# Attention over eight images: low parts of weights, image maxima and head 1's weight turns moved within the first pairs, and the last group worked by halves of its queries

## What was changed

- In the first image, VectorE makes the low parts of `a_c` of pair 2 between the two rows of low probabilities (`between_rows`) and not after the first join; the low parts of `m_w` for heads 2 and 3 are made together in `between_rows` of unit (1, 1, 1); the low part of `a_w` for head 1 goes ahead of the second low queries.
- Image maxima 2 and 3 leave unit (1, 1, 1); maxima 2, 3 and 7 are taken behind the first join of units (3, 0, 1), (2, 0, 1) and (2, 1, 1), and 6 moves to (2, 1, 1).
- In unit (0, 0, 1), ScalarE's second copy of the scores stands between the two exponentials of a row.
- TensorE turns head 1's weights ahead of head 0's product, and makes head 1's product in two halves around the turning of a column; ScalarE keeps head 1's weights after two of the four first tiles.
- The last group is weighed in two halves of its queries, each with accumulators and splits of its own, and the outputs of the first half stand ahead of the last weighing. The stores of the last tiles and new semaphores follow this order and are left out here.

```diff
--- before.py
+++ after.py
@@ -22,7 +22,9 @@
 FIRST_BANKS = (0, 3)
 PREV_BANKS = (0, 1, 6, 7)
-LAST_BANKS = (2, 3, 6, 7)
+LAST_Y_BANKS = ((2, 3), (4, 5))
+LAST_BANKS = (6, 7, 0, 1)
 TOP = 2.0 ** 14
 A_TOP = 2.0 ** 12
...
@@ -311,7 +315,7 @@
                     sp.wait_ge(m_split, HEADS)
                 else:
-                    sp.wait_ge(maxima_taken, 2 * (b - 2))
+                    sp.wait_ge(maxima_taken, {5: 4, 6: 7, 7: 9}[b])
                 sp.sem_inc(sp_begun, 1)
                 see_image(b)
...
@@ -386,11 +390,18 @@
             def a_product(bank, h):
                 weight_product(bank, w_turn[:, 0, h], w_turn[:, 1, h], a_made)
+            def product_rows(bank, left, right, c):
+                for s in range(CT):
+                    mm = pe.matmul(ps[:, bank, c * C:(c + 1) * C], left[:, s, c * P:(c + 1) * P],
+                                   right[:, s, :], start=(s == 0), stop=(s == CT - 1))
+                return mm
+            def half_product(bank, h, c):
+                return product_rows(bank, w_turn[:, 0, h], w_turn[:, 1, h], c)
             def weight_product(bank, left, right, done):
                 for c in range(CT):
-                    for s in range(CT):
-                        mm = pe.matmul(ps[:, bank, c * C:(c + 1) * C], left[:, s, c * P:(c + 1) * P],
-                                       right[:, s, :], start=(s == 0), stop=(s == CT - 1))
+                    mm = product_rows(bank, left, right, c)
                 mm.then_inc(done, 1)
             def turn_v(bank, h):
@@ -483,6 +494,18 @@
                 if c == CT - 1:
                     mm.then_inc(last_made, 1)
+            def last_weigh(part_, c):
+                for j in range(JT):
+                    n, i = j // 4, j % 4
+                    for l, r in parts():
+                        mm = pe.matmul(ps[:, LAST_Y_BANKS[part_][c], 0:2 * P],
+                                       x_nat[:, ((B - 1) % 2) * 4 + i, l, n * 2 + c, :],
+                                       probs_t[:, 1, r, j, part_ * 2 * P:(part_ + 1) * 2 * P],
+                                       start=(j == 0 and (l, r) == (0, 0)),
+                                       stop=(j == JT - 1 and (l, r) == (1, 0)))
+                mm.then_inc(ly_made, 1)
             def weigh(k, half_of, t, c):
                 return weigh_tiles(k, half_of, (2 * t, 2 * t + 1), c)
@@ -512,14 +535,16 @@
             turn_weights(4, 0, 0)
             turn_column(0, 6)
             turn_weights(5, 0, 1)
-            pe.wait_ge(w_kept_act, 2)
-            a_product(0, 0)
             pe.wait_ge(w_in[1], 16)
             turn_weights(1, 1, 0)
             turn_weights(2, 1, 1)
+            pe.wait_ge(w_kept_act, 2)
+            a_product(0, 0)
+            pe.wait_ge(w_kept_act, 4)
+            half_product(3, 1, 0)
             turn_column(1, 7)
-            pe.wait_ge(w_kept_act, 4)
-            a_product(3, 1)
+            half_product(3, 1, 1).then_inc(a_made, 1)
             pe.wait_ge(first_summed, 4)
             pe.wait_ge(a_scale_ready, 1)
@@ -743,22 +768,30 @@
                 for t in (2, 3):
                     mm = weigh(PAIRS - 1, 0, t, c)
                 mm.then_inc(y_made, 1)
             pe.wait_ge(summed, 4 * (2 * f - 1) + SUM["12"])
             pe.wait_ge(added, 1 + GT * (f - 2))
-            for c in range(CT):
-                pe.wait_ge(y_split, 2 * (f - 2) + c + 1)
-                for q in range(GT):
-                    last_out(q, PREV_BANKS[q], c)
+            pe.wait_ge(y_split, 2 * (f - 2) + 1)
+            for q in range(GT):
+                last_out(q, PREV_BANKS[q], 0)
             pe.wait_ge(probs_turned[0], 64 * f)
+            last_weigh(0, 0)
+            pe.wait_ge(y_split, 2 * (f - 2) + 2)
+            for q in range(GT):
+                last_out(q, PREV_BANKS[q], 1)
+            last_weigh(0, 1)
             pe.wait_ge(probs_turned[1], 64 * f)
-            for c in range(CT):
-                for t in range(GT):
-                    mm = weigh(PAIRS - 1, 1, t, c)
-                mm.then_inc(y_made, 1)
+            last_weigh(1, 0)
             pe.wait_ge(added, 1 + GT * (f - 1))
             for c in range(CT):
-                pe.wait_ge(y_split, 2 * (f - 1) + c + 1)
-                for q in range(GT):
+                pe.wait_ge(ly_split, c + 1)
+                for q in (0, 1):
+                    last_out(q, LAST_BANKS[q], c)
+            last_weigh(1, 1)
+            for c in range(CT):
+                pe.wait_ge(ly_split, CT + c + 1)
+                for q in (2, 3):
                     last_out(q, LAST_BANKS[q], c)
         @block.scalar
@@ -860,12 +893,14 @@
                     act.wait_ge(product_made, PRODUCT[after])
                 act.activation(part[:, slot, :], ps[:, U_BANK, :], ACT.Copy).then_inc(copied, 1)
-            def exps(n, half, u, row):
+            def exps(n, half, u, row, between=None):
                 q = u + 2 * row
                 act.wait_ge(exp_bias_ready, 2 * n + row + 1)
                 act.wait_ge(probs_turned[row], 32 * n)
                 act.activation(probs_n[:, row, 0, :], score[:, row, :], ACT.Exp, bias=exp_bias[:, row:row + 1],
                                scale=exp_scale[:, half:half + 1]).then_inc(probs_high, 1)
+                if between:
+                    copy(n + 1, *between)
                 act.activation(score[:, row, :], score[:, row, :], ACT.Exp, bias=exp_bias[:, row:row + 1],
                                scale=exp_scale[:, half:half + 1],
                                accum_out=row_sum[:, half, q:q + 1]).then_inc(probs_ready, 1)
@@ -873,10 +908,12 @@
             keep(0, 4, 0, 0)
             keep(1, 5, 0, 1)
             act.wait_ge(x0_scale_ready, 1)
-            for i in range(4):
-                first_tile(i)
+            first_tile(0)
+            first_tile(1)
             keep(2, 1, 1, 0)
             keep(3, 2, 1, 1)
+            first_tile(2)
+            first_tile(3)
             act.wait_ge(a_made, 1)
             act.wait_ge(spread_ready, 2)
@@ -921,11 +958,14 @@
                     keep_v(1, 7)
                 if not later and half and u == 0:
                     keep_m(1, 5)
+                early = at == (0, 0, 1)
                 if not first:
-                    exps(n - 1, 1 - half if u == 0 else half, 1 - u, 1)
+                    exps(n - 1, 1 - half if u == 0 else half, 1 - u, 1,
+                         ("u2", "6", 1, "12") if early else None)
                 if u == 0 and sevens:
                     q_run(f + 1, "u1")
-                copy(m, "u2", "6", 1, "12")
+                if not early:
+                    copy(m, "u2", "6", 1, "12")
                 if first:
                     keep_a(3, 4)
                 if not later and not half and u == 1:
@@ -957,7 +997,10 @@
                 if first_image and k == 1:
                     if not half and u == 0:
                         act.wait_ge(m_scale_ready, 1)
-                    m_part(2 * half + u)
+                    if not (half and u):
+                        m_part(2 * half + u)
+                    if half and not u:
+                        m_part(3)
                     if not half and u == 1:
                         a_part(3)
                 if at in split_in:
@@ -978,9 +1021,16 @@
             pair(PAIRS - 1, False, True)
             f = 2 * PAIRS
             exps(2 * f - 1, 1, 1, 1)
-            for g in (f - 2, f - 1):
+            for c in range(CT):
+                y_part(f - 2, c)
+            act.wait_ge(last_made, GT)
+            for part_ in range(2):
                 for c in range(CT):
-                    y_part(g, c)
+                    act.wait_ge(ly_made, 2 * part_ + c + 1)
+                    act.activation(y_t[:, 0, c, part_ * 2 * P:(part_ + 1) * 2 * P],
+                                   ps[:, LAST_Y_BANKS[part_][c], 0:2 * P], ACT.Copy,
+                                   scale=Y_DOWN).then_inc(ly_high, 1)
         @block.vector
         def _(dve):
@@ -1029,8 +1079,7 @@
             def image_max(b, part_):
-                if part_ == 0:
-                    dve.wait_ge(x_in[b], 16)
+                dve.wait_ge(x_in[b], 16)
                 i = 2 * (b - FIRST) + part_
                 return largest(half_max[:, i:i + 1], seen[b][:, part_ * (IMAGE // 2):(part_ + 1) * (IMAGE // 2)])
@@ -1234,14 +1283,21 @@
                 bias_of(n, half, 1, "12")
-            seen_in = {(1, 0, 1): (0,), (1, 1, 0): (1,), (1, 1, 1): (2, 3), (2, 0, 1): (4, 5), (2, 1, 0): (6,),
-                       (2, 1, 1): (7,), (3, 0, 0): (8,), (3, 0, 1): (9,), (3, 1, 0): (10,), (3, 1, 1): (11,)}
+            seen_in = {(1, 0, 1): (0,), (1, 1, 0): (1,), (2, 0, 1): (4, 5), (2, 1, 1): (6,), (3, 0, 0): (8,),
+                       (3, 0, 1): (9,), (3, 1, 0): (10,), (3, 1, 1): (11,)}
+            seen_late = {(2, 0, 1): 3, (2, 1, 1): 7, (3, 0, 1): 2}
             split_in = {(2, 0, 0): (2, 0), (2, 1, 0): (3, 1), (3, 0, 0): (0, 2), (3, 1, 0): (1, 3)}
```

(55 more changed lines are left out.)

## The computation

```python
xf = x.reshape(B, -1, C)                              # B = 8, 1024 tokens, C = 256
qkv = jnp.einsum('bnc,cd->bnd', xf, W_qkv).reshape(B, -1, h, 3 * C)      # h = 4
q, k, v = jnp.split(qkv, 3, axis=-1)
atten = jax.nn.softmax(jnp.einsum('bihd,bjhd->bijh', q, k) * C ** -0.5, axis=2)
res = jnp.einsum('bijh,bjhd->bihd', atten, v).reshape(B, -1, h * C)
res = jnp.einsum('bnd,dc->bnc', res, W_out) + b_out + xf
```

## Baseline

| what | us |
|---|---|
| time, median of 3 runs | 1608.43 (1608.28 to 1611.02) |
| the profiled execution: time / span | 1608.12 / 1606.0 |
| PE busy | 1590.0 (99%), 8754 matmuls |
| DVE, ACT, POOL busy | 1267.2, 1083.0, 505.5 |
| PE busy in 0 to 50 / 50 to 100 | 43.01 / 49.56 |
| PE busy in 100 to 150 / 150 to 200 | 47.12 / 48.80 |
| PE busy in 200 to 250 / 250 to 300 | 49.46 / 50.00 |
| PE busy in 1500 to 1550 / 1550 to 1606 | 50.00 / 52.10 of 56 |

### Profiler output for the unedited kernel

The page is one execution under the profiler, slowest core; times in us unless marked ns, Lnnn a source line. Parts: engine busy times, 40 slices in busy tenths (PEclk is TensorE's granted clock), DMA queues, the critical chain, the costliest instruction groups (busy, mean ns, idle before and its releaser), DMA issues. The chain is left out here.

```text
span 1606.0 us, 33814 instructions
## 1 busy us (share of the span) xinstructions
PE 1590.0 (99%) x8754; PEld 863.9 (54%) x8754; DVE 1267.2 (79%) x2645; ACT 1083.0 (67%) x1628; POOL 505.5 (31%) x592
## 2 busy tenths in 40 slices
PE   8999999999999999999999999999999999999999
PEld 6454555555555555555555555555555555555554
DVE  6898887878778877788778788787787787777774
ACT  6666766766766666666667667667667666666663
POOL 4275422443313432323433223333233433211010
PEclk9999999999999999999999999999999999999999
DMA  9557655565455564555645655555554554554544
GB/s 252 92 92 160 138 104 99 98 129 117 92 100 106 115 126 91 96 124 102 127 79 99 136 116 100 100 98 116 104 99 95 101 116 93 99 94 83 111 90 88
DMA packets 628291, 175.74 MB, mean 109 GB/s; under 512 B 604576, under 2 KB 627232, under 8 KB 628256
## 3 DMA queue, kind: packets, MB, share of 16 engines
q1 hardware_dynamic: 628256, 175.32, 54.6%
HBM read 16.91 MB, written 8.39 MB: 16 GB/s over the span
## 5 line engine op out<-in xcount | busy, mean ns | idle before, releaser
L497 PE MATMUL ps<-probs_t,x_nat 128*128 128x512 f16 x3072 | 733.8, 379 | 0.3 <-issue 0.3
L421 PE MATMUL ps<-x_turn,q_t 128*128 (+1 forms) x2688 | 643.7, 379 | 3.4 <-DVE q_t L1083 1.1
L497 PEld LDWEIGHTS ps<-probs_t,x_nat 128*128 (+1 forms) x3072 | 300.5, 98 | 324.5 <-issue 0.9
L1139 DVE TENSOR_TENSOR wqk<-score,wqk 128x1024 f16<-128x1024 f32 x256 | 362.0, 1417 | 141.0 <-ACT score L869 140.7
L421 PEld LDWEIGHTS ps<-x_turn,q_t 128*128 128x128 f16 x2688 | 261.8, 98 | 283.7 <-issue 2.5
L867 ACT ACTIVATE wqk<-score,exp_bias,exp_scale 128x1024 f16<-128x1024 f32 x256 | 316.4, 1236 | 133.0 <-DVE exp_bias L1201 132.9
L861 ACT ACTIVATE wqk<-ps 128x512 f32<-128x512 f32 x384 | 225.4, 587 | 245.8 <-PE ps L421 241.3
L869 ACT ACTIVATE score<-score,exp_bias,exp_scale 128x1024 f32<-128x1024 f32 x256 | 314.4, 1228 | 0.0
L1432 POOL TENSOR_TENSOR q_s<-q_s 128x256 f32<-128x256 f32 x63 | 46.5, 738 | 798.7 <-DVE q_s L1115 751.8
L1173 DVE CUSTOM_DVE_ANT_0 score<-wqk,ps 128x512 f32<-128x512 f32 x256 | 175.9, 687 | 116.6 <-ACT wqk L861 67.3
L1173 DVE CUSTOM_DVE_ANT_0 score<-wqk,ps,row_max 128x512 f32<-128x512 f32 x256 | 190.6, 744 | 22.7 <-DVE row_max L1173 20.3
(11 more groups left out here) (133 smaller groups left out, 975.8 us busy)
## 6 DMA issues: line engine op xcount, KB each, us to landing
probs_t<-wqk SPq DMA_TRANSPOSE x512, 3.1
x_res<-in_x_dram SPq DMA_DIRECT2D x7, 1024.0 KB, 5.9
out_dram<-x_res SPq DMA_DIRECT2D x7, 1024.0 KB, 4.6
wv<-in_x_dram SPq DMA_DIRECT2D x4, 1024.0 KB, 5.8
wqk<-in_L_conv_W_qkv_dram SPq DMA_DIRECT2D x4, 512.0 KB, 7.1
x_res<-in_x_dram SPq DMA_DIRECT2D x2, 512.0 KB, 4.1
wv<-in_L_conv_W_qkv_dram SPq DMA_DIRECT2D x2, 512.0 KB, 5.1
wo<-in_L_conv_W_out_dram SPq DMA_DIRECT2D x1, 1024.0 KB, 7.9
```

What stands on the lines that cost most here:

```text
L421: mm = pe.matmul(ps[:, bank, :], q_t[:, half, l, left, u * P:(u + 1) * P], x_blocks(k, g, r, n, c), start=(begin and (l, r) == (0, 0)), st ...
L497: mm = pe.matmul(ps[:, Y_BANK + c, :], lhs, probs_t[:, half_of, r, j, :], start=(j == 0 and (l, r) == (0, 0)), stop=(j == JT - 1 and (l, r ...
L1139: dve.tensor_tensor(probs_n[:, row, 1, :], score[:, row, :], probs_n[:, row, 0, :], ALU.subtract).then_inc(probs_split, 1)
```

## A guess before measuring

The prediction took TensorE as the bound, with only its waits in the first pairs and the last group's drain open to change: 2.0 + 0.8 + 0.5 + 0.4 = 3.7 us, 1608.4 to 1604.7 us, range 1602.9 to 1607.2.

## Timing with the edit

New time over old: 0.9965, so close to no change.

The changed kernel takes 1603.29 us (median of 11 runs, 1602.79 to 1605.74) against 1609.93 us (median of 11 runs of the kernel before beside them, 1608.03 to 1613.22): a ratio of 0.9965 over all these runs (the two medians alone give 0.9959), with a 95% interval of 0.9956 to 0.9974, so faster by 0.35%. There the change is worth 5.1 us (median 1603.1 of 6 runs against 1608.2 of 14 runs of the kernel before that ran beside the experiments).

A forecast was written before the change was run, and what follows sets the result against it.

The forecast's parts named there:

- the low part of a_w: First pairs: moving it ahead of the low queries shortens TensorE's 1.3 us wait; 0.5 us taken.
- what lies behind the last addition: End of the kernel: no gain named there; the tail as a whole was said to trade evenly, 0.
- That TensorE sets the end: Whole kernel: TensorE is busy 1590.0 of 1606.0 us, so only first-pair waits and the last group's drain can change.
- The low parts of a_c: First pairs: two TensorE waits, 1.5 and 1.2 us; made earlier, with two image maxima moved, 2.0 of 2.7 us gained.
- the wait for row_max: First pairs: 0.8 us wait from VectorE's work ending that unit, where a low part of m_w leaves; 0.8 us gained.
- the join of q_s: First pairs: next bound once a_c is early, about 0.7 us earlier; itself sooner as two image maxima leave.
- The forecast delay: First pairs: ScalarE's copy between two exponentials delays the row's low part, joins and low queries by some tenths.
- Turning head 1's weights earlier in the opening: Opening: turning them inside the 0.7 us wait for probs_t gains about 0.4 us, as a_product then starts later.
- The last group: Tail: 96 short matmuls at most 11.1 us against 10.52 for 48; additions and splits halve, output matmuls stand ahead: 0.
- The way to slower: First pairs and tail: maxima delay score banks 0.5 us each, late low queries, 96 matmuls at 0.12 us: about 1610; slower 0.08.

## Afterwards

### Why the prediction was right, and where it was not

The prediction gave 1604.7 us, 3.7 us less, in a range of 1602.9 to 1607.2; 1603.29 us were measured. Direction and main mechanism held, but three terms were mis-sized: the low part of a_w, that of a_c, and what lies behind the last addition. The main cause of the measured gain is VectorE's moves in the first pairs, which take TensorE's waits away: alone in the kernel before they gave 1604.15 us against 1608.2 at full clock, 4.0 of the 5.1 us. Against these 5.1 us the forecast was 1.4 short: 0.6 in the low part of a_w (one head's query and key weights, multiplied), 0.5 behind the last addition, the rest in small differences. Units are named (pair, half, unit) below, and gains are read from the starts of VectorE's joins of score blocks, set against the same joins of the kernel before.

- That TensorE sets the end, and that only its waits in the first pairs and the ends of the kernel can change, held: it is busy for 1589.5 us after and 1590.0 before, and from unit (3, 0, 0) of the first image on the difference stays at 4.2 us (4.3 at the last joins of the kernel).
- The low parts of a_c (combinations of a_w's quarters), moved to an earlier pause, were given 2.0 us together with the two image maxima that leave the unit ahead, and the wait for row_max that a low part of m_w causes in that unit was given 0.8: 2.8 in all. The joins show 2.9 from unit (1, 1, 0) to the fifth pair. The 0.8 was right: that wait is gone, and with the maxima and the low parts of m_w alone put back it returned with 0.83 us. The 2.0 was too much. That the join of q_s is the next bound, about 0.7 us earlier, held: putting a_c's low parts alone back cost 0.57 and 0.65 us at the two products. But the join itself hardly came sooner for TensorE, which waited 1.48 and 1.20 us at the two products before and 1.05 and 0.46 after, 1.2 us less in all. The sum fits by luck: the rest came from waits that it had not counted, 0.2 us for low queries and 0.3 at a weighing behind the load of image 4, and from pieces that the list of waits does not show.
- The moves do not add up singly. With a_c early and the unit ahead as before 0.20 of the 2.9 us were left, with the unit relieved and a_c late 1.56. In the first case the waits at the two products still fell, to 0.99 and 0.75 us, but the one for row_max was back, and TensorE waited 0.74 us at a weighing whose transposes were issued behind the load of image 4, which started at 120.27 us and not at 112.68.
- The step that failed was the low part of a_w. The prediction took 0.5 us from a wait of 1.3, because the ScalarE copy put between two exponentials would delay the joins and low queries. It measured 1.1 us: with that move alone undone the gain fell by 1.12 us. The copy does no harm and no good: the joins of its unit (0, 0, 1) kept their places within 0.02 us with it and without it. The forecast delay did come to the row's low part, which starts 0.48 us later for it (40.33 us in an opening 0.20 us earlier, against 40.05); but there it took 1.23 us and not 1.68, with the GpSimd operation that ran beside it before all but over, and so ended in its old place. The low queries wait in any case for GpSimd's copy of the queries (40.61 to 43.09 us) and start at 43.15. Before:

```profile
45.14 1.21 DVE L1126 TENSOR_TENSOR q_t<-q_s,q_t 128x1024 f16<-128x1024 f32 x1
...
46.27 0.74 DVE L1048 SCALAR_TENSOR_TENSOR a_w<-a_spare,cols,a_w 128x512 f16<-128x512 f32 x1
...
47.16 2.75 PE L436 MATMUL ps<-x_turn,a_w 128*128 128x512 f16 x12 [1.33 <-DVE a_w L1048]
```

After, the short operation that TensorE waits for goes first, and the long one, which is needed later, behind it:

```profile
44.94 0.74 DVE L1097 SCALAR_TENSOR_TENSOR a_w<-a_spare,cols,a_w 128x512 f16<-128x512 f32 x1
...
45.59 1.22 DVE L1175 TENSOR_TENSOR q_t<-q_s,q_t 128x1024 f16<-128x1024 f32 x1
...
45.83 2.75 PE L447 MATMUL ps<-x_turn,a_w 128*128 128x512 f16 x12 [0.19 <-DVE a_w L1097]
```

- Turning head 1's weights earlier in the opening was given 0.4 us. Two traces of the new opening at full clock are 0.2 and 0.4 us ahead of the kernel before at its end, though their first weights came later (8.44 and 8.24 us against 7.71); the old opening with first weights at 8.35 us was 0.1 us behind. So the size fits, within what the arrival of the first data moves it. And with all but VectorE's moves changed, the span at full clock was 0.6 us shorter, of which 0.2 lie behind the last addition.
- The last group was given 0, and it is 16.92 us against 16.89 up to its last addition. A second step that failed is what the prediction put at nothing behind it: 0.2 us to the end of the span, and the time of an execution beyond its span, which is 1.8 to 1.9 us in every run with the new last group and 2.1 to 2.2 in every one with the old. The new end issues five stores and not six; which part of it gives these 0.5 us was not tried.
- The way to slower had three parts: image maxima between joins, late low queries, and 96 shorter matmuls in the last group. The image maximum behind the first join of unit (2, 0, 1) made its second join 0.4 us later, but the third was on time again; in the two other units with such a maximum no join came later. The second low queries came 0.65 us later behind a_w's low part and held nothing up. The 96 shorter matmuls took 10.5 us (2.62, 5.24 and 2.63 in the chain that ended last), 0.109 each, half of the 0.219 of the 48 longer ones, so as long in all.

### What to carry to other kernels

A wait of the bounding engine is named after the operation that ended last, and what it is worth to move that operation is bounded by the next one behind it (here 1.3 us, of waits of 2.7): find the stretch in which the producing engine fell behind, and empty that too. Of two operations queued on a producer, put the one that the bounding engine needs first ahead, whatever its length; it was worth 1.1 us here. Set the starts of one recurring operation of two traces against each other: differences that change only at a few places show what each part of a change gave, far below the spread of whole runs.

### What the runs showed of the hardware

Where the mean granted clock was below 1, it was lost in the opening: in the three traces of such runs the granted clock is 0.91, 0.91 and 0.83 in the first 20 us and 1.00 in all that follows. TensorE turns the identity 25 times and then waits for the first weights. In one trace of the new opening (the kernel that had only a_w's low part put back) that pause was 2.2 us (6.06 to 8.26), and the granted clock was 0.52 of full speed in the two microseconds behind it, that is mostly at 1.2 GHz, and 0.63 in the next two. From the windows of that trace (stretch, length, busy time of PE, PEld, DVE, ACT and POOL with instructions, granted clock, share of the DMA, GB/s):

```profile
6.00:8.00 2.00, 0.06 (x1) 0.00 (x0) 1.93 (x3) 0.00 (x0) 1.99 (x2) 1.00 0.99 349
8.00:10.00 2.00, 1.74 (x8) 1.74 (x9) 0.92 (x3) 0.59 (x1) 1.92 (x3) 0.52 1.04 397
10.00:12.00 2.00, 2.00 (x13) 1.98 (x12) 0.86 (x5) 1.53 (x4) 1.08 (x1) 0.63 0.50 193
12.00:14.00 2.00, 2.00 (x11) 1.71 (x10) 1.48 (x3) 2.00 (x5) 0.00 (x0) 1.00 0.05 11
```

Pauses of 2.2 and 3.0 us in the two other traces of such runs went the same way (a clock of 0.56 and 0.66 in the two microseconds from 8 us on), and in the changed kernel's trace a pause of 1.8 us left it at 1.00. In another trace of the same opening (the kernel that had only the image maxima and the low parts of m_w put back into unit (1, 1, 1)) a pause of 2.3 us did not lower it either:

```profile
6.00:8.00 2.00, 0.00 (x0) 0.00 (x0) 1.93 (x3) 0.00 (x0) 2.00 (x2) 1.00 1.03 357
8.00:10.00 2.00, 1.63 (x13) 1.39 (x14) 1.24 (x6) 1.06 (x2) 1.92 (x3) 1.00 1.03 380
```

So the length of the pause alone does not decide. With 35 turns in the kernel before the pause was 0.6 us, and all 11 runs had a mean clock of 1.000, where 20 of 34 runs with 25 turns had less.

VectorE's low part of the probabilities takes 1.22 to 1.23 us where GpSimd is idle, and took 2.09 us while GpSimd cut up the next image, just ahead of the joined q_s that TensorE still waits for; no run took that away. The Trainium skill's page "SBUF — State Buffer", section "SBUF: two separate sides", says that VectorE and GpSimd share one pair of ports: of an operation of VectorE with two inputs from SBUF and one of GpSimd that reads SBUF, the one that starts first holds the pair for its whole length. The 2.09 against 1.23 us agree with that (GpSimd's operation began at 121.27 us and took 1.48, VectorE's began at 121.74). So does another such operation, which took 1.23 us although a copy of GpSimd began 0.28 us behind its start (40.33 and 40.61): there the copy was the longer one, 2.48 us against 1.68 for the same copy at 112.01 us.
